# Graph attention in eight batches: row sums spread over the partitions by way of device memory

## The edit

The row of s_i and the largest sum of each partition stand in one tile of 17 columns. In step 9 SyncE writes it, turned, to a row in device memory (element by element), waits until it is written, and reads the row into all 128 partitions. The row in SBUF, the second sums and the scales have two halves, for even and odd batches. VectorE takes the scales in step 10, before in step 11. The constants and tiles of the old way fall away.

```diff
-    SPREADS = {6: 0, 7: 1, 8: 2, 9: 3, 10: 4}
+    ROW_OUT, SCALE = max(SUMS) + 1, max(SUMS) + 2
+    COLS = STEPS + 1
...
+    row = nc.dram_tensor("row", (COLS * P,), f32, kind="Internal").ap()
...
-        si = sb("si", [P, N])
-        si_next = sb("si_next", [P, N])
-        BITS = 3
-        part_of = sb("part_of", [P, BITS, GT], bf16)
-        rest = sb("rest", [P, BITS - 1, GT])
-        PR = BITS * GT
-        own = sb("own", [PR, GT, P], bf16)
-        part_row = sb("part_row", [PR, GT, P], bf16)
-        ones_b = sb("ones_b", [PR, P], bf16)
+        spread_row = sb("spread_row", [P, 2, COLS * P])
+        si, row_max = spread_row[:, :, 0:N], spread_row[:, :, N:COLS * P]
...
-        s1 = sb("s1", [P, STEPS])
-        s2_next = sb("s2_next", [P, STEPS])
-        s2 = sb("s2", [P, STEPS])
+        columns = sb("columns", [P, COLS])
+        s1, l1max = columns[:, 0:STEPS], columns[:, STEPS:COLS]
+        s2 = sb("s2", [P, 2, STEPS])
...
+        xscale, unscale = [small[:, c:c + 1] for c in (4, 5)], [small[:, c:c + 1] for c in (6, 7)]
...
+            def write_row(b):
+
+
+                wait(sp, scale_part, b, 3, 1)
+                wait(sp, row_in, b - 1, 16, 0)
+                sp.dma_start(row.rearrange("(t p) -> p t", p=P), columns[:, :], allow_slow_non_contiguous=True).then_inc(row_out, 16)
+
+            def read_row(b):
+
+                wait(sp, row_out, b - 1, 16, 16)
+                wait(sp, rect_done, b - 1, STEPS, 0)
+                wait(sp, max_read, b - 1, 1, 0)
+                sp.dma_start(spread_row[:, b % 2, :],
+                             row.rearrange("(o n) -> o n", o=1).to_broadcast([P, COLS * P])).then_inc(row_in, 16)
+
             def step(b, l):
                 if real(b, l, CAST - 1):
                     turn_mask(*place(b, l + CAST - 1))
+                if l == ROW_OUT and follows(b):
+                    write_row(b + 1)
                 if real(b, l, CAST + 1):
                     load_adj(*place(b, l + CAST + 1))
+                if l == ROW_OUT and follows(b):
+                    read_row(b + 1)
...
-            def parts(b, k):
-
-                wait(pool, sums_vec, b, 2 * STEPS, 2 * (GT * k + GT))
-                wait(pool, parts_turned, b - 1, GROUPS, k)
-                done, per_batch = (2 * BITS - 1) * k, (2 * BITS - 1) * GROUPS
-                for i in range(BITS):
-                    value = rest[:, i - 1, :] if i else s1[:, GT * k:GT * k + GT]
-                    if i:
-                        wait(pool, parts_made, b - 1, per_batch, done)
-                    nc.gpsimd.tensor_copy(part_of[:, i, :], value).then_inc(parts_made, 1)
-                    done += 1
-                    if i < BITS - 1:
-                        wait(pool, parts_made, b - 1, per_batch, done)
-                        nc.gpsimd.tensor_tensor(rest[:, i, :], value, part_of[:, i, :], ALU.subtract).then_inc(parts_made, 1)
-                        done += 1
-
             def step(b, l):
-                if spreads(b, l) in range(GROUPS):
-                    parts(b + 1, SPREADS[l])
...
-            def take_spread(b, k):
-
-                wait(act, spread_done, b, GROUPS + 1, k + 1)
-                nc.scalar.activation(si_next[:, GT * P * k:GT * P * (k + 1)], aux[:, :], ACT.Copy).then_inc(spread_read, 1)
...
-                    wait(act, switched, b - 1, 1, 1)
-                nc.scalar.activation(score_of(b, t), si[:, :], ACT.Prelu, bias=s2[:, t:t + 1],
+                elif t == 0:
+                    wait(act, row_in, b - 1, 16, 16)
+                    wait(act, sums_vec, b, 2 * STEPS, 2 * STEPS)
+                nc.scalar.activation(score_of(b, t), si[:, b % 2, :], ACT.Prelu, bias=s2[:, b % 2, t:t + 1],
...
-            def turn_parts(b, k):
-
-                wait(pe, spread_read, b, GROUPS, k)
-                wait(pe, max_read, b, 1, 0)
-                wait(pe, parts_made, b - 1, (2 * BITS - 1) * GROUPS, (2 * BITS - 1) * (k + 1))
-                nc.tensor.transpose(aux_b, part_of.rearrange("p i t -> p (i t)"), ident_b[:, :]).then_inc(parts_turned, 1)
-
-            def spread_sums(b, k):
-
-                wait(pe, terms_done, b - 1, GROUPS, k + 1)
-                nc.tensor.matmul(aux[:, :], ones_b[:, :], part_row[:, :, :], start=True, stop=True).then_inc(spread_done, 1)
-
-            def spread_max(b):
-                wait(pe, scale_part, b, 3, 1)
+            def spread_max():
...
-                    if k == 1 and spreads(b, l - 1) in range(GROUPS):
-                        spread_sums(b + 1, SPREADS[l - 1])
                     if k == 1 and real(b, l, SPLIT):
                         project(*place(b, l + SPLIT))
-                    if k == IT - 1 and spreads(b, l) in range(GROUPS):
-                        turn_parts(b + 1, SPREADS[l])
-                if spreads(b, l) == GROUPS:
-
-                    wait(pe, spread_read, b + 1, GROUPS, GROUPS)
-                    spread_max(b + 1)
...
+                if t == 0:
+                    wait(dve, row_out, b - 1, 16, 0)
+                    wait(dve, rect_done, b - 1, STEPS, 0)
+                for side, sums in enumerate((s1, s2[:, b % 2, :])):
...
-            def part_rows(b, k):
-
-
-                wait(dve, parts_turned, b - 1, GROUPS, k + 1)
-                wait(dve, spread_done, b, GROUPS + 1, k)
-                nc.vector.tensor_tensor(part_row[:, :, :],
-                                        aux_b.rearrange("r (o c) -> r o c", o=1).to_broadcast([PR, GT, P]),
-                                        own[:, :, :], ALU.mult).then_inc(terms_done, 1)
...
-            def take_unscale(b):
-
-                wait(dve, hleaky_done, b, STEPS, 0)
-                nc.vector.tensor_copy(unscale, unscale_cur).then_inc(unscale_done, 1)
-
             def scales(b):
 
 
-                wait(dve, spread_done, b, GROUPS + 1, GROUPS + 1)
-                wait(dve, xhi_done, b, STEPS, 0)
-                wait(dve, xlo_done, b, STEPS, 0)
-                wait(dve, unscale_done, b, 1, 0)
-                nc.vector.reduce_max(xmax, aux[:, 0:P], AX.X).then_inc(max_read, 1)
+                if b == 0:
+                    dve.wait_ge(spread_done, GROUPS + 1)
+                    source = aux[:, 0:P]
+                else:
+                    wait(dve, row_in, b - 1, 16, 16)
+                    wait(dve, xhi_done, b - 1, STEPS, 0)
+                    wait(dve, xlo_done, b - 1, STEPS, 0)
+                    wait(dve, hleaky_done, b - 1, STEPS, 0)
+                    source = row_max[:, b % 2, :]
+                nc.vector.reduce_max(xmax, source, AX.X).then_inc(max_read, 1)
                 wait(dve, max_read, b, 1, 1)
                 nc.vector.tensor_scalar(xmax, xmax, TINY, None, ALU.max).then_inc(scale_part, 1)
                 wait(dve, scale_part, b, 3, 2)
                 nc.vector.reciprocal(xinv, xmax).then_inc(scale_part, 1)
-                nc.vector.tensor_scalar(unscale_cur, xmax, wunit, None, ALU.mult)
+                nc.vector.tensor_scalar(unscale[b % 2], xmax, wunit, None, ALU.mult)
                 wait(dve, scale_part, b, 3, 3)
-                nc.vector.tensor_scalar(xscale, xinv, TOP, None, ALU.mult).then_inc(scale_done, 1)
-
-            def switch(b):
-
-                wait(dve, rect_done, b, STEPS, 0)
-                wait(dve, spread_read, b, GROUPS, GROUPS)
-                nc.vector.tensor_copy(si[:, :], si_next[:, :])
-                nc.vector.tensor_copy(s2[:, :], s2_next[:, :]).then_inc(switched, 1)
...
-                    part_rows(b + 1, SPREADS[l - 1])
-                if l == STEPS - SCORE:
-                    take_unscale(b)
-                if spreads(b, l - 1) == GROUPS:
-                    scales(b + 1)
...
-                if l == STEPS - RECT and follows(b):
-                    switch(b + 1)
+                if l == SCALE and follows(b):
+                    scales(b + 1)
```

More of the change, by code:

```diff
@@ L93, in graph_attention_resnorm @@
         small = sb("small", [P, 16])
-        l1max, xmax, xinv = (small[:, c:c + 1] for c in range(3))
-        xscale, unscale_cur, unscale = (small[:, c:c + 1] for c in range(5, 8))
+        xmax, xinv = (small[:, c:c + 1] for c in range(2))
+        xscale, unscale = [small[:, c:c + 1] for c in (4, 5)], [small[:, c:c + 1] for c in (6, 7)]
         wmax, wtop, winv, wscale, wunit = (small[:, c:c + 1] for c in range(9, 14))
@@ L132, in graph_attention_resnorm @@
         junk_a = pb("junk_a", [P, 2, D])
-        aux_b = aux[0:PR, 0:P // 2].bitcast(bf16)
         turned = junk_a[:, :, :].rearrange("p s d -> p (s d)").bitcast(bf16)
@@ L189, in graph_attention_resnorm @@
         sums_act = sem("sums_act")
[L190 to L193, removed]
+        row_out = sem("row_out")
+        row_in = sem("row_in")
         spread_done = sem("spread_done")
@@ L198, in graph_attention_resnorm @@
         scale_done = sem("scale_done")
-        switched = sem("switched")
-        unscale_done = sem("unscale_done")
         block = ctx.enter_context(nc.Block())
```

(96 more changed lines are left out.)

## The program it belongs to

```python
# x (8, 2048, 512) f32; adj (8, 2048, 2048) int32, 0 or 1; W (512, 512), a (1024, 1) f32
Wh = jnp.matmul(h, W)
a1 = a[:F_out, 0]
a2 = a[F_out:, 0]
s_i = Wh @ a1
s_j = Wh @ a2
e = _leaky(s_i[:, :, None] + s_j[:, None, :])
e = jnp.where(adj > 0, e, jnp.float32(-9000000000000000.0))
attention = jax.nn.softmax(e, axis=1)
h_prime = jnp.einsum('bij,bjf->bif', attention, Wh)
# output: _layernorm(x + _leaky(h_prime), axis=-1), with ALPHA = 0.2
```

## The kernel as it stood

| what | value |
|---|---|
| median of 3 executions | 1743.72 us (1743.52 to 1743.95) |
| the profiled execution, its own time | 1747.83 us |
| its span in the trace | 1746.0 us |
| TensorE busy | 1702.8 us, 98% of the span |
| VectorE busy | 1508.3 us, 86% |
| ScalarE busy | 1261.1 us, 72% |
| GpSimd busy | 510.1 us, 29% |
| packets of the transfers | 604528, 80.0% of 16 DMA engines' span |
| bytes moved, mean | 211 GB/s |
| stretch 1137.6 to 1150.9: share of the DMA engines, rate | 1.00, 289 GB/s |
| L731, two matmuls for the largest sum, a batch | 0.4 us busy |

### Its profile

One profiled execution on the slowest core, in us unless ns is written; L12 is line 12 of the kernel. 1 busy time (PEld: TensorE's weight loads), 2 busy tenths in 40 slices (PEclk: granted clock), 3 DMA queues, 4 the chain that ended last, 5 costly groups with the idle time before them and its releaser, 6 DMA issues.

```text
span 1746.0 us, 24314 instructions
## 1 busy us (share of the span) xinstructions
PE 1702.8 (98%) x7866; PEld 770.5 (44%) x7866; DVE 1508.3 (86%) x2345; ACT 1261.1 (72%) x1580; POOL 510.1 (29%) x465
## 2 busy tenths in 40 slices
PE   5999999999999999999999999999999999999998
PEld 3444444444444444444444444444444444444443
DVE  8989889798897989889897997979989699896748
ACT  7877579766797757976578766886669776697535
POOL 0003137120471305603065120741127310271002
PEclk9999999999999999999999999999999999999999
DMA  8998779977799777988779877897778987698415
GB/s 278 212 248 214 167 185 261 250 201 197 201 261 237 206 184 209 266 234 204 189 215 269 220 192 206 218 265 213 197 187 246 241 220 175 193 261 228 94 36 169
DMA packets 604654, 368.90 MB, mean 211 GB/s; under 512 B 407920, under 2 KB 538992, under 8 KB 604528
## 3 DMA queue, kind: packets, MB, share of 16 engines
q1 hardware_dynamic: 604528, 367.36, 80.0%
HBM read 235.14 MB, written 33.55 MB: 154 GB/s over the span
## 4 chain that ended last, share of the span: by engine, by line
PE 80%; DVE 7%; DMA 5%; issue 4%; ACT 3%; SPq 0%; DVEq 0%; ACTq 0%; POOLq 0%; POOL 0%
PE main L790 21%; PE main L792 21%; PE main L791 21%; PE proj L759 17%; DMA xt<-x_parts 2%; DVE prob_lo L987 1%; ACT acc L606 1%; DMA adj_sb<-in_adj 1%; DVE acc L1044 1%; DVE score L977 1%; DVE junk_d L899 1%; ACT acc L599 1%; DVE mask L1016 1%; DMA out_y<-acc 0%; DVE val_lo L999 0%
## 5 line engine op out<-in xcount | busy, mean ns | idle before, releaser
L790 PE MATMUL main<-val_hi,prob_hi 128*128 128x512 f16 x2032 | 770.5, 379 | 0.0
L792 PE MATMUL main<-val_hi,prob_lo 128*128 128x512 f16 x2032 | 770.1, 379 | 0.0
L791 PE MATMUL main<-val_lo,prob_hi 128*128 128x512 f16 x2032 | 770.1, 379 | 0.0
L759 PE MATMUL proj<-w_hi,xt 128*128 128x512 f16 x1024 | 328.2, 382 | 11.4 <-DVE val_lo L999 6.0
L987 DVE TENSOR_TENSOR prob_lo<-score,prob_hi 128x2048 f16<-128x2048 f32 x124 | 283.2, 2284 | 55.5 <-ACT prob_hi L561 55.5
L792 PEld LDWEIGHTS main<-val_hi,prob_lo 128*128 128x128 f16 x2032 | 198.8, 98 | 239.8
L790 PEld LDWEIGHTS main<-val_hi,prob_hi 128*128 128x128 f16 x2032 | 198.8, 98 | 237.6 <-issue 0.3
L791 PEld LDWEIGHTS main<-val_lo,prob_hi 128*128 128x128 f16 x2032 | 198.9, 98 | 235.9 <-issue 0.3
L1044 DVE TENSOR_TENSOR acc<-main,acc 128x512 f32<-128x512 f32 x384 | 260.6, 679 | 44.8 <-PE main L792 42.6
L977 DVE CUSTOM_DVE_ANT_0 score<-mask_t,score 128x2048 f32<-128x2048 bf16 x124 | 286.1, 2308 | 0.0
L561 ACT ACTIVATE prob_hi<-score 128x2048 f16<-128x2048 f32 x124 | 235.9, 1902 | 58.8 <-PE main L792 58.7
(11 more groups left out here) (101 smaller groups left out, 1384.5 us busy)
## 6 DMA issues: line engine op xcount, KB each, us to landing
adj_sb<-in_adj SPq DMA_DIRECT2D x256, 512.0 KB, 4.8
x_ring<-in_x SPq DMA_DIRECT2D x240, 256.0 KB, 5.2
x_sb<-in_x SPq DMA_DIRECT2D x123, 256.0 KB, 5.3
out_y<-acc SPq DMA_DIRECT2D x28, 768.0 KB, 3.9
out_y<-acc SPq DMA_DIRECT2D x21, 512.0 KB, 3.1
mask_t<-mask SPq DMA_TRANSPOSE x248, 3.3
prob_hi<-in_x SPq DMA_DIRECT2D x3, 1024.0 KB, 9.8
xt<-x_parts SPq DMA_TRANSPOSE x128, 3.8
```

The lines of the kernel that those rows point to most:

```text
L759: last = nc.tensor.matmul(proj[:, :], xt[:, pt % 2, side, k * P:(k + 1) * P], r_[:, k, :], start=(k == 0 and n == 0), stop=(k == KT - 1 an ...
L790: nc.tensor.matmul(main[k][:, :], ph, val_hi[:, first + j, :], start=(j == 0), stop=False)
L791: nc.tensor.matmul(main[k][:, :], ph, val_lo[:, first + j, :], start=False, stop=False)
L792: last = nc.tensor.matmul(main[k][:, :], pl, val_hi[:, first + j, :], start=False, stop=(j == GT - 1))
```

## Expected

TensorE, busy 98% of the span, was taken to bound the kernel: 3.4 us a batch, 24 us over seven, gives 1720 us; late transposed tiles give back some 9 us. Predicted 1728 us, range 1716 to 1753.

## On the chip

Change in run time: +4.2%.

The changed kernel takes 1815.86 us (median of 4 executions, 1810.90 to 1823.11) where the kernel before takes 1743.63 us beside it (1743.52 to 1743.95). The ratio is 1.0417, 95% interval 1.0381 to 1.0453: 72 us slower. The executions after spread over 12 us, those before over 0.4 us.

What follows compares the result with a forecast made beforehand.

Steps and rivals of the forecast that it cites:

- TensorE bounds the kernel, and what it loses is time at the end: TensorE is busy 98% of the span, its matmuls nearly gapless where the change acts, so work taken from it shortens the kernel.
- The gain: Per later batch TensorE loses four transposes, four spreading matmuls and two small matmuls: 3.4 us, 24 us over seven batches.
- A wait of 0.63 us for VectorE: At one spreading matmul the projection also waits for VectorE; removing that wait was counted as 0.63 us a batch.
- The two matmuls of the largest sum: Two small TensorE matmuls of the largest sum go away in each later batch, saving 0.5 us a batch.
- A spreading matmul without a wait: Each of four spreading matmuls taken from TensorE per later batch was counted as 0.32 us.
- The write is 5 us of work for the DMA engines: SyncE's write of 2,176 4-byte elements takes 5 us, is issued at 1238.4 and lands at about 1246 to 1249.
- The doubt about the write: The prediction's reservation that small writes may take more than the estimated 5 us.
- The transposed x tile lands 1 to 2 us late: Behind write and read, the next x tile's transpose lands 1 to 2 us late once a batch, returning some 9 us.
- The read of 1.1 MB, 3.8 us at full rate: Reading the row back brings 1.1 MB, 3.8 us at 289 GB/s, ahead of the transpose of the next x tile.
- VectorE and ScalarE have slack for their waits on the row: VectorE and ScalarE were said to have slack for waiting on the row; no size given.
- The worst case named: Element writes take twice the estimate, the transposed tile lands 6 us late each batch, about 1760 us; slower by over 0.2%: 0.28.
- the rival that the text itself prices: The strongest way to the other side, slow element writes delaying the transposed tile: about 1760 us, above the range's 1753 us.

## Looking back

### Why the prediction was wrong

The prediction gave 1728 us (1716 to 1753) and the kernel takes 1815.86 us.

The main cause of the measured outcome is the write of the row as 4-byte elements side by side in device memory. It lands 15.6 us after its issue (14.5 to 18.0, seven writes), holds up the transfers behind it, and TensorE waits 85.8 us in all for transposed x tiles. With both transfers of the row left out the kernel took 1723.1 us; with this write alone put back, and only VectorE waiting for it a batch later, 1787.5 us; with the same write, in the same order, but its elements 64 bytes apart, 1722.6 us. So 64 us of the 93 us between the kernel without transfers and the changed one come from how densely the elements lie in memory. The other 31 us are the read, which costs them only behind this slow write, as shown below.

Point by point:

- *TensorE bounds the kernel, and what it loses is time at the end.* This held. Without the transfers of the row the kernel took 1723.1 us, the kernel before 1743.4 us beside it. The gain was put at 24 us, 3.4 us a batch, and measured 20.3 us, 2.9 us a batch. Two terms were too large. A wait of 0.63 us for VectorE was counted in each of the seven batches, but the trace of the kernel before has such a wait at only 3 of the 28 matmuls that spread the sums, 2.7 us in all. The two matmuls of the largest sum were put at 0.5 us a batch and cost 0.22 us. A spreading matmul without a wait was put too low, 0.32 us, and costs 0.41 us.
- *The write is 5 us of work for the DMA engines, 2,176 packets at the page's mean of 37 ns on 16 engines, and lands 8 to 11 us after its issue.* This is the step that failed. The write took 15.6 us, and the transfers behind it were held up meanwhile. With the elements 64 bytes apart it took 6.4 us, less than the forecast allowed. The busy time of the engines was not what was missed: with this write alone their share was 80.4% of 1787.2 us, against 81.1% of 1721.0 us without it, over 15,344 packets more, which gives 43 ns a packet as an estimate. The delay is time in which the engines show as idle, and a price taken from their busy time cannot contain it. The doubt about the write was put as small writes being slow; how close they lie was not considered.
- *The transposed x tile lands 1 to 2 us late, and 9 of the 24 us are given back.* The right transfer and the right wait of TensorE were named, and the size was wrong, as it rests on the write's. TensorE's waits for transposed tiles are 85.8 us, 5.7 us with both transfers left out: 80 us, 11.4 us a batch. The lower clock behind each wait, for which the sum had no term, adds 14.7 us: the seven projections behind the waits take 4.2 to 5.3 us instead of 2.59 us.
- *The read of 1.1 MB, 3.8 us at full rate, delays the transpose behind it.* It took 7.6 us to land. It costs 31 us in the changed kernel (1815.9 against 1784.5 us for the write and SyncE's wait without the read), and moving it behind the transpose gave 1786.6 us. But with the row sums written in runs of 64 bytes, the largest sums left out, and SyncE's wait and a read of 1.0 MB left where the change has them, the kernel took 1723.4 us, although that read took 7.6 us to land as well. In the kernel before, about 10 us lie between the transpose's issue and its use, and the median transpose lands in 3.8 us. The slow write uses up that slack, and the read comes on top.
- *VectorE and ScalarE have slack for their waits on the row.* The runs agree: after the change neither shows a wait for the row, nor in the kernel that took 1723.4 us.
- *The worst case named: elements twice as slow, a tile 6 us late, 1760 us.* Its price was too low. With the write alone TensorE waited 6.9 us a batch, close to the 6 us of this case, and the kernel took 1787.5 us, as the lower clock behind each wait added 17.3 us to the 48.6 us of waits. With the read on top it was 11.4 us a batch. The chance of 0.28 for a slower kernel and the upper bound of 1753 us, below the time of that very case, were both too small.

A first explanation fell as well. SyncE waits 95.5 us in the changed kernel for the write to land, which looks like the cause. With the write alone, without that wait and without the read, the kernel took 1787.5 us, with the wait 1784.5 us: without it the transpose was issued on time, and its issue took 7.28 us instead of 1.23 us. A wait that the trace shows can stand in front of a delay that comes without it.

The Trainium skill, page "DMA: Bandwidth & Descriptors", section "Specifications", says that transfers below 512 bytes are read-modify-write in the DMA engine. The runs here agree only in part: 128 elements within 512 bytes took 8.7 us to land, but 2,176 elements of the same size, 64 bytes apart, took 6.4 us, so size alone does not set the price.

### What to carry to other kernels

Before a column is turned into a row by way of device memory, look at how its elements lie there: single elements side by side, from many partitions, were slow here, 15.8 us for 2,176 of them, and held up the transfers behind them, although nobody waited for them in that step. Write each partition's data as one run (2.0 us here), or keep single elements apart (6.4 us here), and price such a transfer from a row of the same shape, not from a mean over all packets. When a wait stands on the chain, take the wait away and leave the work, and then take the work away too, before the wait is called the cause; and let a range reach the rival that the text itself prices. No run here has the whole computation with a quick write: in the kernel that took 1723.4 us the largest sums are left out and the row sums come back in another order.

### What was not expected of the hardware

- 2,176 elements of 4 bytes take 15.8 us (median) to land in device memory side by side, 6.4 us in the same order 64 bytes apart, and 7.1 us with each partition's elements together and 64 bytes apart. 128 single elements in 512 bytes take 8.7 us, while 2,048 values in 128 runs of 64 bytes take 2.0 us.
- With the slow write alone under way and a transpose being issued behind it, the 16 DMA engines show a share of 0.31 and move 28 GB/s over 10 us: they look mostly idle, and still the transpose is late. A low DMA share does not mean that there is room.
- The delay shows as a long issue in SyncE's queue, 7.28 us for a transpose that otherwise takes 1.23 us, and not as a wait on a semaphore.
- After TensorE had stood idle for 8.9 us, in the changed kernel, the granted clock was 0.56 over the next 12 matmuls, and they took 4.82 us instead of 2.59 us. Over the whole kernel such projections added 14.7 us to 80 us of waits. A wait on the bounding engine costs more than its length.
